# A post-norm decoder layer: full-height products, written-out attention turns, and a value product three steps behind

**Profile.** One profiled execution on the slowest core, in us unless ns is written; L12 is line 12 of the kernel. 1 busy time (PEld: TensorE's weight loads), 2 busy tenths in 40 slices (PEclk: granted clock), 3 DMA queues, 4 the chain that ended last, 5 costly groups with the idle time before them and its releaser, 6 DMA issues. The chain is left out here.

```text
span 3676.6 us, 46383 instructions
## 1 busy us (share of the span) xinstructions
PE 3202.6 (87%) x14332; PEld 2467.7 (67%) x14332; DVE 1937.2 (53%) x3186; ACT 1660.6 (45%) x2915; POOL 1436.5 (39%) x1095
## 2 busy tenths in 40 slices
PE   5989999888499999997788999938999999999993
PEld 3777777776388888886667777735666666666662
DVE  3565655565322222221555555536777787687772
ACT  2665665566211111111334334425666566566561
POOL 1676666666133333332333322330133233233244
PEclk9999999999799999998888888868999999999996
DMA  3333333333400000001156566564433333333331
GB/s 102 93 103 89 99 82 85 89 85 88 135 35 34 34 34 34 34 34 38 66 165 177 152 159 159 145 178 115 115 105 106 106 107 106 106 103 101 108 103 39
DMA packets 219981, 353.79 MB, mean 96 GB/s; under 512 B 27817, under 2 KB 95921, under 8 KB 219906
## 3 DMA queue, kind: packets, MB, share of 16 engines
q1 hardware_dynamic: 219906, 353.00, 33.0%
HBM read 191.28 MB, written 110.12 MB: 82 GB/s over the span
## 5 line engine op out<-in xcount | busy, mean ns | idle before, releaser
L423 POOL TENSOR_TENSOR a_pT_l<-a_pT,a_pT_h 128x512 fp32r<-128x512 f32 (+1 forms) x384 | 419.9, 1123 | 278.8 <-ACT a_pT_h L513 277.9
L1688 ACT ACTIVATE c_pT_h<-c_ps 128x512 fp32r<-128x512 f32 x512 | 302.0, 596 | 294.3 <-PE c_ps L1851 254.9
L1749 DVE TENSOR_TENSOR c_pT_l<-c_ps,c_pT_h 128x512 fp32r<-128x512 f32 x512 | 338.9, 681 | 95.7 <-ACT c_pT_h L1688 95.7
L1743 DVE TENSOR_REDUCE c_nmax<-c_ps 128x1 f32<-128x1024 f32 x260 | 315.9, 1215 | 91.5 <-PE c_ps L1844 91.1
L903 ACT ACTIVATE m_g_f<-m_bank,m_b 128x512 f32<-128x512 f32 x128 | 88.0, 688 | 571.3 <-PE m_bank L129 571.3
L939 DVE CAST m_g_h<-m_g_f 128x512 fp32r<-128x512 f32 x128 | 70.5, 555 | 515.0 <-ACT m_g_f L903 515.0
L1851 PE MATMUL c_ps<-c_ident,c_pr 128*128 128x128 f32 x2048 | 317.9, 279 | 13.4 <-DVE c_oT L1761 8.8
L857 POOL TENSOR_TENSOR m_g_l<-m_g_f,m_g_h 128x512 fp32r<-128x512 f32 x128 | 165.8, 1297 | 394.3 <-DVE m_g_h L939 394.3
L1851 PEld LDWEIGHTS c_ps<-c_ident,c_pr 128*128 128x128 f32 x2048 | 259.3, 144 | 84.9 <-issue 11.2
L1678 ACT ACTIVATE c_pr<-c_ps,c_nmax 128x1024 f32<-128x1024 f32 x260 | 289.6, 1114 | 47.3 <-DVE c_nmax L1743 45.9
L513 ACT ACTIVATE a_pT_h<-a_pT 128x512 fp32r<-128x512 f32 (+1 forms) x384 | 189.0, 550 | 262.0 <-PE a_bank L725 233.2
(11 more groups left out here) (235 smaller groups left out, 7737.1 us busy)
## 6 DMA issues: line engine op xcount, KB each, us to landing
c_KS<-k_halves SPq DMA_DIRECT2D x67, 512.0 KB
c_VS<-v_halves SPq DMA_DIRECT2D x66, 512.0 KB, 4.2
v_halves<-p_V SPq DMA_DIRECT2D x8, 4096.0 KB, 12.8
c_QS<-q_halves SPq DMA_DIRECT2D x67, 256.0 KB
a_QS<-a_q_h SPq DMA_DIRECT2D x262, 64.0 KB, 2.0
a_KS<-a_k_h SPq DMA_DIRECT2D x262, 64.0 KB, 2.0
k_halves<-p_kT_h SPq DMA_DIRECT2D x16, 1024.0 KB, 12.6
k_halves<-p_kT_l SPq DMA_DIRECT2D x16, 1024.0 KB, 16.4
```

Source lines behind the costliest of these rows:

```text
L423: pool.tensor_tensor(pT_l[:, m % 2, piece(j)], pT[:, m % 2, piece(j)], pT_h[:, m % 2, piece(j)].bitcast(F32), ALU.subtract).then_inc(pl_re ...
L1688: act.activation(pT_h[:, (m * KT + k) % RING, :], bank[bank_of(n)], ACT.Copy).then_inc(ph_ready, 1)
L1743: dve.tensor_reduce(nmax[:, 0, at:at + 1], ps[:, b:b + 2, :].rearrange("p a k -> p (a k)"), AX, ALU.min)\
L1749: dve.tensor_tensor(pT_l[:, slot, :], bank[bank_of(n)], pT_h[:, slot, :].bitcast(F32), ALU.subtract)\
```

**Old kernel.**

- time, median of 3: 3663.2 us
- its runs: 3662.78 to 3666.97 us
- the profiled execution: time / span: 3678.37 / 3676.6 us
- TensorE busy, whole span: 3202.6 us (87%)
- VectorE, ScalarE, GpSimd busy: 1937.2, 1660.6, 1436.5 us
- attention, 520 to 640 us: TensorE, VectorE, ScalarE, GpSimd busy of 120 us: 110.13, 71.73, 75.39, 79.77 us; clock 0.94
- cross attention, 2780 to 2940 us: the same of 160 us: 147.77, 121.12, 97.09, 53.80 us; clock 0.99

**Reference program.**

```python
# part 1, 16 heads of 32
qkv = rmsnorm(x) @ qkv_w + qkv_b
context = q_cos . cumsum(k_cos v) + q_sin . cumsum(k_sin v)
norm    = q_cos . cumsum(k_cos)   + q_sin . cumsum(k_sin)
h = x + (context / (norm + EPS)) @ out_w + out_b
# part 3, 8 heads of 64; the mask holds for the first 512 of 1024 keys
sim = einsum('bhid,bhjd->bhij', qn, kn)
sim = where(full_mask, sim, neg)
out = softmax(sim) @ v
out = out @ W_out + b_out
# part 4
z = einsum('bsd,od->bso', activation_quant(simple_rms_norm(x)), w_deq) + bias
```

**Patch.**

1. The bias products of the attention phase (one ahead of every group of 12 products) and the two low score products of cross attention, which contract over 64 or 96 rows, contract over 128 rows; the rows added hold zeros on one side. The key tile `KM` grows to all 1024 keys and is loaded so.
2. The attention loop over 8 batches becomes a first turn without `y`, a loop over 6, and a last turn without the next batch's `x`, `k`, `q`, `v`. Every engine gets the same three pieces.
3. In cross attention the value product runs 3 steps behind the transpose (LAG 3), and of the four score tiles the first moves from step 1 to step 0, while the others stay at 2, 4 and 5.

```diff
-    order = []
-    for h in range(H1):
-        order.append(("s", h))
-        order += plan.get(h, [])
-        if h >= 2:
-            order.append(("o", h - 2))
-    order += [("v", 0), ("o", H1 - 2), ("o", H1 - 1)] + [("v", t) for t in range(1, TT)]
+    def schedule(behind, ahead):
+
+        order = []
+        for h in range(H1):
+            order.append(("s", h))
+            order += [(what, m) for what, m in plan.get(h, []) if behind or what != "y"
+                      if ahead or not (what == "x" or what in ("q", "k") and m >= NC)]
+            if h >= 2:
+                order.append(("o", h - 2))
+        order += [("v", 0)] if ahead else []
+        order += [("o", H1 - 2), ("o", H1 - 1)]
+        order += [("v", t) for t in range(1, TT)] if ahead else []
+        fills, ring, other = [], 0, 0
...
+    before0 = plus(start, fills_of(b for _, b in opening))
+    before1 = plus(before0, fills_of(b for _, b in fills0))
+    before2 = plus(before1, fills_of((B - 2) * [b for _, b in fills1]))
+    looped = plus(before2, fills_of(b for _, b in fills2))
+    first = planned(order0, fills0, before0, 0)
+    steady = planned(order1, fills1, before1, 1)
+    final = planned(order2, fills2, before2, B - 1)
     bank_end, count_end, _, _ = plan_banks(closing, looped)
     after = plus(looped, fills_of(b for _, b in closing))
 
...
-            with pe.Fori(0, B) as i:
+            def turn(i, work):
...
+            turn(0, first)
+            with pe.Fori(1, B - 1) as i:
+                turn(i, steady)
+            turn(B - 1, final)
...
-                pe.matmul(bank[b][:, :], ones[0:2 * D1, 0:P], biases[0:2 * D1, 0:E], start=True, stop=False)
+                pe.matmul(bank[b][:, :], ones_top[:, :], biases[:, 0:E], start=True, stop=False)
...
-                pe.matmul(bank[b][:, :], biases[2 * D1:P, col], ones[2 * D1:P, :], start=True, stop=False)
+                pe.matmul(bank[b][:, :], biases[:, col], ones[:, :], start=True, stop=False)
...
     RING = 6
-    LAG = 2
-    SCORE_STEPS = (1, 2, 4, 5)
+    LAG = 3
+    SCORE_STEPS = (0, 2, 4, 5)
     BETWEEN = (0, 1, 1, 2)
     HELD = ('y', 'x', 'z', 'i', 'o')
-    MASKED = D2 + 32
 
...
-        KM = sb("KM", [MASKED, 2, L], F32R)
+        KM = sb("KM", [P, 2, KV], F32R)
...
-                sp.dma_start(KM[0:D2, p, :].bitcast(F32), k_d[bass.ds(m * P, D2), L:KV]).then_inc(qk_loaded[p], 16)
-                sp.dma_start(KM[D2:D2 + 1, p, :].bitcast(F32), rows_d[bass.ds(b, 1), :]).then_inc(qk_loaded[p], 16)
+                sp.dma_start(KM[0:D2, p, :].bitcast(F32), k_d[bass.ds(m * P, D2), :]).then_inc(qk_loaded[p], 16)
+                sp.dma_start(KM[D2:D2 + 1, p, L:KV].bitcast(F32), rows_d[bass.ds(b, 1), :]).then_inc(qk_loaded[p], 16)
...
                         q = [QS[:, p, part, k * P:(k + 1) * P] for part in range(2)]
-                        pe.matmul(ps[:, b + 1, :], q[1][0:MASKED, :], KM[:, p, :], start=True, stop=False)
-                        pe.matmul(ps[:, b, :], q[1][0:D2, :], KS[0:D2, p, 0:L], start=True, stop=False)
+                        pe.matmul(ps[:, b + 1, :], q[1], KM[:, p, L:KV], start=True, stop=False)
+                        pe.matmul(ps[:, b, :], q[1], KM[:, p, 0:L], start=True, stop=False)
                         pe.matmul(ps[:, b + 1, :], q[0], KS[:, p, L:KV], start=False, stop=True)
                         pe.matmul(ps[:, b, :], q[0], KS[:, p, 0:L], start=False, stop=True).then_inc(full[b], 1)
```

More of the change, by code:

```diff
@@ L150, in attention_phase @@
             9: [("x", 0), ("x", 1)], 10: [("x", 2), ("x", 3)], 11: [("k", 4)], 12: [("q", 4)], 13: [("k", 5)], 14: [("q", 5)]}
-    order = []
-    for h in range(H1):
-        order.append(("s", h))
-        order += plan.get(h, [])
-        if h >= 2:
-            order.append(("o", h - 2))
-    order += [("v", 0), ("o", H1 - 2), ("o", H1 - 1)] + [("v", t) for t in range(1, TT)]
[L158 to L168, removed]
+    def schedule(behind, ahead):
[10 more added lines that the diff above has]
+        fills, ring, other = [], 0, 0
+        for what, m in order:
+            if what == "s":
+                for j in range(PIECES):
+                    fills.append((f"s{m}.{j}", ring % 4))
+                    ring += 1
+            elif what == "o":
+                fills.append((f"o{m}", 4 + m % 2))
+            else:
+                fills.append((f"{what}{m}", 6 + other % 2))
+                other += 1
+        return order, fills
     opening = [(f"x{f}", f) for f in range(FT)] + [(f"v{t}", (4, 5, 0, 1)[t]) for t in range(TT)]
@@ L171, in attention_phase, with planned @@
     closing = [(f"y{t}", t) for t in range(TT)]
-    per_turn = fills_of(b for _, b in fills)
     full, free, start = banks
     bank_pre, count_pre, _, _ = plan_banks(opening, start)
-    bank_of, count, _, looped = plan_banks(fills, plus(start, fills_of(b for _, b in opening)))
+    def planned(order, fills, before, turn0):
+        bank_of, count, _, _ = plan_banks(fills, before)
+        return order, bank_of, lambda n, i: count(n, i - turn0), fills_of(b for _, b in fills)
+    order0, fills0 = schedule(False, True)
+    order1, fills1 = schedule(True, True)
+    order2, fills2 = schedule(True, False)
+    before0 = plus(start, fills_of(b for _, b in opening))
[5 more added lines that the diff above has]
+    final = planned(order2, fills2, before2, B - 1)
     bank_end, count_end, _, _ = plan_banks(closing, looped)
@@ L195, in attention_phase @@
         ones = sb("ones", [P, L], F32R)
+        ones_top = sb("ones_top", [P, P], F32R)
         eps_rows = sb("norm_eps", [P, 1])
@@ L344, in _ @@
                 stack(h)
-            with sp.Fori(0, B) as i:
-                issue = {12: (), 13: (15, 16), 14: (18,), 15: (17,)}
-                added = {m + 1: t for m, todo in plan.items() for what, t in todo if what == "y"}
+            def turn(i, work):
+                order, bank_of, count, per_turn = work
+                issue = {12: (), 13: (15,), 14: (), 15: ()} if work is final else {12: (), 13: (15, 16), 14: (18,), 15: (17,)}
+                added = {m + 1: t for m, todo in plan.items() for what, t in todo if what == "y"} if work is not first else {}
                 for h in range(H1):
@@ L352, in _ @@
                         sp.wait_ge(free[bank_of(n)], count(n, i) + 1)
-                        sp.dma_start(tile_rows(h_d, (i + B - 1) % B, t), R[:, t % 2, :]).then_inc(h_stored[t % 2], 16)
+                        sp.dma_start(tile_rows(h_d, i - 1, t), R[:, t % 2, :]).then_inc(h_stored[t % 2], 16)
                     if h - 1 in added:
                         t = added[h - 1]
-                        sp.wait_ge(h_stored[t % 2], (i * 2 + t // 2 + 1) * 16)
-                        residual((i + B - 1) % B if t < 2 else i, (t + 2) % TT)
-                    if h == 11:
+                        sp.wait_ge(h_stored[t % 2], ((i - 1) * 2 + t // 2 + 1) * 16)
+                        residual(i - 1 if t < 2 else i, (t + 2) % TT)
+                    if h == 11 and work is not final:
                         n = f"x{FT - 1}"
@@ L367, in _ @@
                         stack(ahead)
+            turn(0, first)
+            with sp.Fori(1, B - 1) as i:
+                turn(i, steady)
+            turn(B - 1, final)
             for t in range(TT):
@@ L372, in _ @@
                 if t < 2:
-                    sp.wait_ge(h_stored[t % 2], (B * 2 + t // 2 + 1) * 16)
+                    sp.wait_ge(h_stored[t % 2], ((B - 1) * 2 + t // 2 + 1) * 16)
                     residual(B - 1, t + 2)
             for k in range(2):
-                sp.wait_ge(h_stored[k], (B + 1) * 2 * 16)
-            sp.wait_ge(x_loaded, 16 * (B + 2))
+                sp.wait_ge(h_stored[k], B * 2 * 16)
+            sp.wait_ge(x_loaded, 16 * (B + 1))
             for k in range(SLOTS):
-                sp.wait_ge(stacked[k], LOADS * (B * USES[k] + 1))
+                sp.wait_ge(stacked[k], LOADS * B * USES[k])
         @block.gpsimd
@@ L388, in _ @@
                 pool.memset(V_all[:, t, H1 // 2 * PAIR:H1 // 2 * PAIR + D1].bitcast(F32), 1.0).then_inc(preset, 1)
-            pool.memset(ones[:, :].bitcast(F32), 1.0).then_inc(preset, 1)
             pool.memset(cT_h[:, :, :].bitcast(F32), 0.0).then_inc(preset, 1)
             pool.memset(cT_l[:, :, :].bitcast(F32), 0.0).then_inc(preset, 1)
-            pool.wait_ge(preset, PRESET + 3)
+            pool.memset(ones[:, :].bitcast(F32), 0.0).then_inc(preset, 1)
+            pool.memset(ones_top[:, :].bitcast(F32), 0.0).then_inc(preset, 1)
+            pool.wait_ge(preset, PRESET + 4)
+            pool.memset(ones[2 * D1:P, :].bitcast(F32), 1.0).then_inc(preset, 1)
+            pool.wait_ge(preset, PRESET + 5)
+            pool.memset(ones_top[0:2 * D1, :].bitcast(F32), 1.0).then_inc(preset, 1)
+            pool.wait_ge(preset, PRESET + 6)
             pool.sem_inc(c_ready, 1)
@@ L397, in invert, with add_parts @@
```

(57 more changed lines are left out.)

**Outcome.** Faster: a run takes 2.4% less time than it did.

The changed kernel took 3576.2 us (median of 4 runs, 3570.0 to 3583.1) against 3663.8 us (median of 4): a ratio of 0.976, 95% interval 0.9741 to 0.9779, a gain of 88 us. The forecast was 3518 us, with a range of 3450 to 3580 us.

A forecast was written before the change was run, and what follows sets the result against it. TensorE was taken to bound both attention and cross attention, with VectorE close behind in the latter. About 80 us from attention and some 65 us from cross attention sum to 145 us: 3518 us, range 3450 to 3580 us.

The forecast's parts named there:

- Attention: Attention phase: bias products some 45 us and written-out turns some 32 us, together about 80 us gained.
- tall bias product: Attention: 128-row bias products save 0.3 to 0.4 us a group, some 45 us for the 128 groups that stay.
- The written-out turns: Attention loop: dropping 12 groups of 13 products saves 40 us of TensorE, of which some 32 us show past GpSimd.
- Price of a score tile: Cross attention: a tile's four products fall from 1.39 to 0.88 us, up to 130 us of TensorE over 256 tiles.
- Half of it was to show: Cross attention: VectorE comes close behind TensorE, so only about half of the up to 130 us shows.
- The longer lag and the moved score tile: Cross attention: the lag can take back part of 53 us of low-part waits, but most of this wait moves.
- the wait would move to the first transposes: Cross attention: a head's first transpose still waits for the last score tile's minimum and exponential, so most waiting moves there.
- The step that failed: Cross attention: some 65 us gained, from TensorE's saving shared with VectorE and the longer lag; no loop-end cost named.
- The way to a slower kernel: Cross attention: step-0 minimum delays low parts some 4 us a head boundary, 250 us, ending near 3710 us; slower chance 0.04.

**Why the prediction was right in its direction and range, and too large in size.**

The change made the kernel 88 us faster, 3576.2 us against 3663.8. The forecast was 3518 us, 145 us faster; the time lies in the range of 3450 to 3580 us, 4 us inside its upper end. The main cause of the outcome is that TensorE's products of 64 and 96 rows became cheaper and 12 groups of needless ones went, and that in cross attention much of what this freed was lost again at each jump back of the loop, where ScalarE and VectorE stood until instructions were loaded. With the loop of cross attention written out, and nothing else changed, the kernel took 3526.5 us: 50 us of the 58 us that the forecast had too much. The same edit on the kernel before gained only 11 us (3658.6 us against 3669.5).

- **Attention: 80 us forecast, 70 measured** (the first MLP product starts at 919.1 us instead of 988.9). The forecast's 0.3 to 0.4 us for each tall bias product was right: with the attention loop back and these products kept, the phase ended 53.6 us earlier than before, which is 0.38 us for each of that kernel's 140 groups and some 49 us for the 128 that the changed kernel has (45 forecast). The written-out turns were mis-sized: forecast at 32 us of their 40 us of TensorE, they gave 16 us on top of the tall products, 21 us with what these had saved in the 12 groups that went: in turns without filler products TensorE waits for GpSimd's low parts (1.85 and 1.48 us in the last turn) and for VectorE (3.07 us), and the wait for the very last low part grew from 3.33 to 8.57 us.
- **Price of a score tile: 1.39 to 0.88 us forecast, 1.01 measured.** The first product of a tile still takes 0.32 us. TensorE lost 97 us of work, not 130. Half of it was to show; with the low products short again and all else as changed the kernel took 3633.9 us, so 58 us of it do. The forecast counted 65 for this term, so its two errors, the price and the share, nearly cancel.
- **The longer lag and the moved score tile: part of 53 us of waits forecast, nothing measured in the sum.** With the old order and the tall products the kernel took 3573.6 us, against 3576.2. In the changed kernel the heads inside a turn take 3.2 us less than with the old order, and the stretch over the turn's end 3.0 us more. That the wait would move to the first transposes was right: TensorE's wait for the low parts went from the value product (53.4 us) to the transposes (97.2 us), 38 us of it at the six jumps.
- **The step that failed** is that cross attention was counted as one steady stretch, in which a saving of TensorE's is only shared with VectorE. Its loop ends were put at nothing, though the trace of before had them: ScalarE stood 3.8 to 4.2 us at each jump back with no other engine as the reason ("issue"), and it cost little there, 29.0 us for the stretch over the jump against 27.9 where there is none. In the changed kernel ScalarE and VectorE stood 4.6 to 7.2 us and a jump cost 8.0 us: six jumps, 48 us. Without the jumps cross attention takes 1180.2 us with the short products and the old order and 1110.4 us as changed, 70 us less where 65 were forecast.
- **The way to a slower kernel**, with a score tile's minimum at step 0 holding up the low parts by 4 us at each head, did not come about: the plain heads of the first turn take 12.2 to 13.1 us instead of 13.4 to 13.8, and of the distances from head to head in a steady turn only the fourth grew, from 14.7 to 16.2 us. TensorE's longest wait between two jumps is 2.06 us, once a turn.

What the engines wait for at a jump is shown. It is bound to the jump, since the same instructions without it have no stall; it is not the output's store, since ScalarE still stands 4.6 to 5.9 us with the store moved to another place (3577.4 us); and it is there with the old order and with the short products. It ends with a load of instructions: at all 36 jumps back of the six kernels that have them an 8 KB packet of the kind "instruction" starts 1.8 to 2.4 us before ScalarE goes on. Around the changed kernel's first jump there are six such packets in 15 us, around one of the kernel before two, and in the same place with the loop written out none of its queue. The Trainium skill, "Runtime: NRT & Kernel Launch", section "Instruction fetch mechanics", says that instructions are prefetched purely in sequence and that this is mostly hidden. By that rule a jump back can find nothing prefetched while straight code goes on; the trace agrees, with 7.20 us for VectorE at the jump and no gap in the same place without it. The Trainium skill, "Advanced Engine Details and Errata", section "Control Flow Timing", has a compare-and-branch at about 108 ns; behind the jump here the traces show 4.6 to 7.2 us in the changed kernel, so where instructions have to be loaded the measurement decides.

Why a jump cost 1.1 us before and 8.0 us after is shown in parts, and they are not taken apart to the end. With the old order and tall products it cost 6.0 us, with the new order and short products 8.8, so TensorE's greater speed is not the only reason. VectorE lacked instructions in these too, and not in the kernel before; nor did it in the changed kernel with its attention loop over all eight turns again, where a jump cost 6.5 us although cross attention's own code is the same. That this comes from where the loop's instructions then lie is argued. ScalarE's stall is longer because the packet starts later, 2.5 to 4.9 us into it instead of 1.9 to 2.3; the loads and stores of the moment fill the transfer engines until then, but the loads of q, k and V were not moved, so that they hold the packet up is argued as well.

**What to carry to other kernels.**

Read the price of a short product from start to start, and look at its neighbours too: of the 0.38 us that a score tile saved, the tall product behind the short ones gave 0.10, and of the 0.38 us of a bias group the bias product itself only 0.19. Before you count on a quicker engine, lay one turn of the loop out head by head and compare the stretch over the jump back with the same stretch where there is no jump (here the fall from the first, written-out turn): a stall that costs little in one kernel can cost 8 us a turn in the next. The packets of the kind "instruction" among the transfers show where instructions are loaded. And a change of the code in one phase can lengthen a jump in another: the two more copies of the attention turn gave 16 us there and took 6 back in cross attention. And work taken from the bounding engine at the ends of a phase is worth only what the others allow, here 16 us of 40.

**What the runs showed of the hardware.**

- At a jump back of cross attention's loop (a turn of some 140 us) ScalarE stands 3.8 to 7.5 us over all the kernels that have it, and in four of the six VectorE 4.8 to 7.2 us at the same time, until a packet of instructions has been loaded. In the 690 us from 2690 to 3380 us, mostly steady turns, the looped kernel loads 50 packets of 8 KB, and the one with the turns written out fewer, 21 of these and 27 of 16 KB, which the loop doesn't need:

```profile
q14 instruction: 50, 0.41, 0.2%
```

```profile
q8 instruction: 27, 0.44, 0.3%
q14 instruction: 21, 0.17, 0.1%
```

- A wait that the profile gives no reason ("issue") need not be one for instructions. With cross attention written out TensorE's value products wait 23.3 us in 32 waits of that name; the looped kernel has the same waits at the same items under VectorE's name, 21.8 us in 28, besides 1.2 us in 4 of its written-out first turn. So they are no price of writing the turns out.

```profile
PE c_ps L1916 <- issue: 23.3, 32, 1.7
```

- A product of 64 or 96 rows of contraction among products of 128 rows raises the distance from start to start to 0.41 to 0.43 us for itself and 0.33 us for the tall one behind it, where tall ones follow each other at 0.23 us. Filling it up with zeros to 128 rows is quicker, although it does more: a score tile takes 1.01 us instead of 1.39.
